# Three products of the 74-row key tile stacked into two of 128 and 94 rows, in a graph-attention and mixture-of-experts kernel

### Which function is being tuned?

```python
q, k, v = [(xn @ W).reshape(8, n, 256) for W in (Wq, Wk, Wv)]     # xn = layernorm(x)
a = einsum('hnd,hmd->hnm', q, k) / 16 + adj + adj
mask = adj == 0.0
a = where(mask, 0.0, softmax(where(mask, -1e6, a)))
x = x + einsum('hnm,hmd->hnd', a, v).transpose(1, 0, 2).reshape(n, 2048) @ Wout
x = x + moe(layernorm(x))      # 8 experts, top 2, 256 -> 1024 -> 256
```

### Which lines change?

With 54 = 128 - 74 (`MORE`) and 20 = 74 - 54 (`REST`), the last key tile is laid out so that the 74 rows of high x high, the 74 of high x low and the 74 of low x high (222 in all) stand in two matmuls: the first has 74 rows of high x high and 54 of high x low; the second has 74 rows of low x high and the 20 left of high x low. Columns 1354 to 1407 of the high `prow`, zero before, now hold a second copy of the high probabilities of the first 54 keys of the tile, and 20 columns of the low `prow` hold the other 20. VectorE writes the low part of `vo`'s last tile to `vo_low`, and three DMAs for each head put the rows in their places. `attend` waits for these DMAs (`vo_tail`) instead of `proj_lo`. Some semaphores of the routing are merged; their waits stay.

```diff
@@ turn (SyncE)
+                if t == 0:
+                    sp.wait_ge(s["proj_lo"], GROUPS * (h + 1))
+                    for dst, src in ((vo[TAIL:P, 0, T - 1, :], vo_low[0:MORE, :]), (vo[TAIL:TAIL + REST, 1, T - 1, :], vo_low[MORE:TAIL, :]),
+                                     (vo[0:TAIL, 1, T - 1, :], vo[0:TAIL, 0, T - 1, :])):
+                        sp.dma_start(dst, src).then_inc(s["vo_tail"], 16)
                 sp.wait_ge(s["p_hi"], i + 1)
...
@@ probs_hi (ScalarE)
-                copy(prow[:, 0, 0:N], prob[:, 0:N], 1.0).then_inc(s["p_hi"], 1)
+                copy(prow[:, 0, 0:N], prob[:, 0:N], 1.0)
+                copy(prow[:, 0, N:NP], prob[:, NP - P:N - REST], 1.0).then_inc(s["p_hi"], 1)
...
@@ probs_lo (VectorE)
+                V.tensor_copy(prow[:, 1, N:N + REST], prow[:, 0, N - REST:N])
                 V.tensor_tensor(prow[:, 1, 0:N], prob[:, 0:N], prow[:, 0, 0:N], ALU.subtract).then_inc(s["p_lo"], 1)
...
@@ group (VectorE)
+                if k == GROUPS - 1:
+                    V.scalar_tensor_tensor(vo_low, src[:, 3, :], scale, hi[:, 3, :], ALU.mult, ALU.subtract)
+                    hi, lo, src = hi[:, 0:3, :], lo[:, 0:3, :], src[:, 0:3, :]
                 V.scalar_tensor_tensor(lo, src, scale, hi, ALU.mult, ALU.subtract).then_inc(s["proj_lo"], 1)
...
@@ attend (TensorE)
-                    pe.wait_ge(s["proj_lo"], GROUPS * (h + 1))
+                    pe.wait_ge(s["vo_tail"], 48 * (h + 1))
...
-                for c, k in enumerate(rows):
-                    for b in range(2):
-                        last = M.matmul(out_ps, probT[0:k, i % 2, 0, c * P:(c + 1) * P], vo[0:k, b, c, :], start=c == 0 and b == 0, stop=False)
+                for c in range(T):
+                    for b in range(2 if c < T - 1 else 1):
+                        last = M.matmul(out_ps, probT[:, i % 2, 0, c * P:(c + 1) * P], vo[:, b, c, :], start=c == 0 and b == 0, stop=False)
                 last.then_inc(s["av_hi_done"], 1)
                 pe.wait_ge(s["turned_lo"], 16 * (i + 1))
-                for c, k in enumerate(rows):
-                    last = M.matmul(out_ps, probT[0:k, i % 2, 1, c * P:(c + 1) * P], vo[0:k, 0, c, :], start=False, stop=c == T - 1)
+                for c in range(T):
+                    k, part = (P, 0) if c < T - 1 else (TAIL + REST, 1)
+                    last = M.matmul(out_ps, probT[0:k, i % 2, 1, c * P:(c + 1) * P], vo[0:k, part, c, :], start=False, stop=c == T - 1)
```

More of the change, by code:

```diff
@@ L37 @@
 TAIL = N - (T - 1) * P
+MORE = P - TAIL
+REST = TAIL - MORE
 TP = T // 2
@@ L68 @@
 S_G = 2.0 ** 10
-assert BLOCKS == 4 * QUADS + 1
+assert BLOCKS == 4 * QUADS + 1 and PG[2][1] == 4
 MASKED = -1.0e6
@@ L137, in build @@
         wo_s = m.take(2 * DT * D, F16).rearrange("p (s f n) -> p s f n", s=2, f=DT)
+        vo_low = wo_s[:, 1, 0, :]
         wo_or_xs = m.take(2 * DT * D, F16)
@@ L247, in build @@
             tail_zero masks_made masks_ready pads_ready prob_pad
-            wo_free wo_loaded wo_hi proj_done proj_hi proj_lo
+            wo_free wo_loaded wo_hi proj_done proj_hi proj_lo vo_tail
             qk_done logits_done shift_ready exp_done p_hi p_lo turned_hi turned_lo av_hi_done av_done recip_ready norm_ready acc_done
@@ L252, in build @@
             gate_in wg_hi wg_lo gate_done glog_ready top8_ready idx_ready idxf_ready gap_ready expgap_ready den_ready gate1_ready
-            gate_ready onehot_ready chosen_ready rank_done countsi_ready padi_ready padf_ready ends_ready
-            base_e_ready slot_e_ready pick_ready slotf_ready sloti_ready rowf_ready blockf_ready
+            gate_ready onehot_ready chosen_ready rank_done countsi_ready padf_ready ends_ready
+            base_e_ready slot_e_ready slotf_ready sloti_ready rowf_ready blockf_ready
             row_hot_ready block_hot_ready block_id_ready token_done spare_ready token_ready
@@ L491, in _ @@
             pool.wait_ge(s["half_set"], 1)
-            gp.memset(prow[:, :, N:NP], 0.0).then_inc(s["prob_pad"], 1)
+            gp.memset(prow[:, 1, N + REST:NP], 0.0).then_inc(s["prob_pad"], 1)
             gp.memset(qT[:, :, :, N:QW], 0.0).then_inc(s["pads_ready"], 1)
@@ L974, in _ @@
             dve.wait_ge(s["countsi_ready"], 1)
-            V.tensor_scalar(padi, countsi, -P, None, ALU.bitwise_and).then_inc(s["padi_ready"], 1)
-            dve.wait_ge(s["padi_ready"], 1)
+            V.tensor_scalar(padi, countsi, -P, None, ALU.bitwise_and).then_inc(s["countsi_ready"], 1)
+            dve.wait_ge(s["countsi_ready"], 2)
             V.tensor_copy(padf, padi).then_inc(s["padf_ready"], 1)
@@ L984, in _ @@
             dve.wait_ge(s["slot_e_ready"], 1)
-            V.tensor_tensor(pick, one, slot_e.unsqueeze(1).to_broadcast([P, 2, T, E]), ALU.mult).then_inc(s["pick_ready"], 1)
-            dve.wait_ge(s["pick_ready"], 1)
+            V.tensor_tensor(pick, one, slot_e.unsqueeze(1).to_broadcast([P, 2, T, E]), ALU.mult).then_inc(s["slot_e_ready"], 1)
+            dve.wait_ge(s["slot_e_ready"], 2)
             V.tensor_reduce(slotf, pick, AX.X, ALU.add).then_inc(s["slotf_ready"], 1)
@@ L1208, in attend @@
                 out_ps = ps[:, O_BANK[t % 2], 0:D]
-                rows = [P if c < T - 1 else TAIL for c in range(T)]
                 pe.wait_ge(s["turned_hi"], 16 * (i + 1))
-                for c, k in enumerate(rows):
-                    for b in range(2):
-                        last = M.matmul(out_ps, probT[0:k, i % 2, 0, c * P:(c + 1) * P], vo[0:k, b, c, :], start=c == 0 and b == 0, stop=False)
+                for c in range(T):
+                    for b in range(2 if c < T - 1 else 1):
+                        last = M.matmul(out_ps, probT[:, i % 2, 0, c * P:(c + 1) * P], vo[:, b, c, :], start=c == 0 and b == 0, stop=False)
                 last.then_inc(s["av_hi_done"], 1)
                 pe.wait_ge(s["turned_lo"], 16 * (i + 1))
-                for c, k in enumerate(rows):
-                    last = M.matmul(out_ps, probT[0:k, i % 2, 1, c * P:(c + 1) * P], vo[0:k, 0, c, :], start=False, stop=c == T - 1)
+                for c in range(T):
+                    k, part = (P, 0) if c < T - 1 else (TAIL + REST, 1)
+                    last = M.matmul(out_ps, probT[0:k, i % 2, 1, c * P:(c + 1) * P], vo[0:k, part, c, :], start=False, stop=c == T - 1)
                 last.then_inc(s["av_done"], 1)
```

### What did one profiled run look like?

The page is one execution under the profiler, slowest core; times in us unless marked ns, Lnnn a source line. Parts: engine busy times, 40 slices in busy tenths (PEclk is TensorE's granted clock), DMA queues, the critical chain, the costliest instruction groups (busy, mean ns, idle before and its releaser), DMA issues.

```text
span 1076.7 us, 24125 instructions
## 1 busy us (share of the span) xinstructions
PE 1024.9 (95%) x9610; PEld 819.4 (76%) x9610; DVE 692.0 (64%) x1239; ACT 449.2 (42%) x696; POOL 317.2 (29%) x226
## 2 busy tenths in 40 slices
PE   5999999999999999999999999999999966999996
PEld 5767886788679766977697779777976745889995
DVE  6899547655674577457645764577456675666664
ACT  5454334433443454344434443444344371333442
POOL 1000053215322522252226222622320002455542
PEclk9999999999999999999999999999999976999998
DMA  9665827762877377536873776377457699744442
GB/s 346 238 107 111 142 79 155 145 137 86 155 149 130 114 138 150 140 100 128 147 147 95 132 155 145 86 146 144 115 143 118 104 331 344 151 76 75 76 76 30
DMA packets 307531, 150.37 MB, mean 140 GB/s; under 512 B 276608, under 2 KB 296310, under 8 KB 306272
## 3 DMA queue, kind: packets, MB, share of 16 engines
q1 hardware_dynamic: 297248, 124.46, 52.6%
q0 software_dynamic: 10176, 24.39, 9.3%
HBM read 56.96 MB, written 23.61 MB: 75 GB/s over the span
## 4 chain that ended last, share of the span: by engine, by line
PE 86%; DVE 5%; DMA 5%; issue 2%; ACT 1%; SPq 1%; POOLq 0%; POOL 0%; ACTq 0%; DVEq 0%
PE ps L1127 58%; PE ps L1213 18%; PE ps L1217 9%; DMA arena<-arena 4%; DVE arena L791 1%; ACT arena L592 1%; DVE arena L852 1%; DVE arena L814 1%; DMA arena<-yn_rows_dram,arena 1%; DVE arena L801 0%; DMA arena<-in_x_dram 0%; DMA out_dram<-arena 0%; PE ps L1289 0%; PE ps L1265 0%; SPq L351 0%
## 5 line engine op out<-in xcount | busy, mean ns | idle before, releaser
L1127 PE MATMUL ps<-arena 128*128 128x169 f16 (+7 forms) x6570 | 708.7, 269 | 15.2 <-DVE arena L852 4.5
L1127 PEld LDWEIGHTS ps<-arena 128*128 128x128 f16 (+1 forms) x6570 | 528.5, 99 | 180.6 <-issue 8.0
L1213 PE MATMUL ps<-arena 128*128 128x256 f16 (+1 forms) x1936 | 225.9, 272 | 0.3 <-DMA arena<-arena 0.3
L617 ACT ACTIVATE arena<-arena,shift 128x1354 f32<-128x1354 f32 x88 | 125.4, 1425 | 214.5 <-DVE arena L814 183.3
L1213 PEld LDWEIGHTS ps<-arena 128*128 128x128 f16 (+1 forms) x1936 | 189.1, 98 | 25.9 <-issue 0.6
L801 DVE CUSTOM_DVE_ANT_0 arena<-ps,arena 128x1354 f32<-128x1354 f32 x88 | 137.6, 1564 | 98.0 <-PE ps L1127 64.2
L814 DVE TENSOR_TENSOR arena<-arena 128x1354 f16<-128x1354 f32 x88 | 146.7, 1667 | 57.2 <-DMA arena<-arena 28.3
L510 POOL TENSOR_TENSOR arena<-arena,wscale 128x1024 f32<-128x1024 f32 x32 | 62.6, 1957 | 407.9 <-DMA arena<-in_L_ffn_W_dram 328.0
L592 ACT ACTIVATE arena<-ps 128x676 f16<-128x676 f32 (+4 forms) x132 | 99.5, 760 | 197.8 <-PE ps L1127 196.7
L592 ACT ACTIVATE arena<-arena 128x1354 f16<-128x1354 f32 (+4 forms) x134 | 143.1, 1083 | 85.7 <-DMA arena<-arena 78.8
L852 DVE SCALAR_TENSOR_TENSOR arena<-ps,arena 128x678 f16<-128x678 f32 (+3 forms) x120 | 108.8, 915 | 106.5 <-ACT arena L592 106.4
(11 more groups left out here) (136 smaller groups left out, 328.1 us busy)
## 6 DMA issues: line engine op xcount, KB each, us to landing
arena<-in_L_ffn_W_dram SPq DMA_DIRECT2D x32, 512.0 KB, 4.4
w_split_dram<-arena POOLq DMA_DIRECT2D x32, 512.0 KB, 5.1
arena<-w_split_dram SPq DMA_DIRECT2D x8, 2048.0 KB, 11.9
arena<-in_adj_dram SPq DMA_DIRECT2D x1, 4062.0 KB, 17.9
arena<-arena SPq DMA_TRANSPOSE x217, 3.7
arena<-in_L_gnn_Wk_dram SPq DMA_DIRECT2D x4, 512.0 KB, 6.4
arena<-in_L_gnn_Wq_dram SPq DMA_DIRECT2D x4, 512.0 KB, 9.0
arena<-in_L_gnn_Wv_dram SPq DMA_DIRECT2D x4, 512.0 KB, 12.1
```

The lines of the kernel that those rows point to most:

```text
L617: A.activation(prob[:, 0:N], logits, ACT.Exp, bias=shift[:], scale=1.0 / HALF, accum_out=col(sums, t)).then_inc(s["exp_done"], 1)
L1127: last = M.matmul(dst, lhs(a), rhs(b), start=start and n == 0, stop=stop and n == 2)
L1213: last = M.matmul(out_ps, probT[0:k, i % 2, 0, c * P:(c + 1) * P], vo[0:k, b, c, :], start=c == 0 and b == 0, stop=False)
```

### How long did it take before?

| what | value |
|---|---|
| time, median of 3 runs | 1075.57 us |
| profiled execution, its own time | 1078.7 us |
| profiled execution, span | 1076.7 us |
| TensorE busy | 1024.9 us (95%), 9610 matmuls |
| VectorE busy | 692.0 us (64%) |
| ScalarE busy | 449.2 us (42%) |
| granted TensorE clock, mean | 0.982 |
| chain that ended last: TensorE's share | 86% |
| of it `attend`, L1213 and L1217 | 18% and 9% |
| DMA transposes, median from issue to landing | 3.7 us |

### Faster or slower?

New time over old: 0.9916, so faster.

| | before | after |
|---|---|---|
| time, median | 1075.28 us (4 runs, 1074.06 to 1075.84) | 1066.72 us (4 runs, 1065.66 to 1068.42) |
| profiled execution, its own time | 1078.7 us | 1066.91 us |
| profiled execution, span | 1076.7 us | 1065.0 us |

The ratio is 0.9916, with a 95% interval of 0.9903 to 0.9929: 8.6 us faster. The two profiled executions lie 11.8 us apart, since that of before was 3.4 us above its median; what the traces show has to be read with that in mind.

What follows compares the result with a forecast made beforehand. The prediction took TensorE to set the time, with attention matmuls back to back. From 1075.6 us it took off 9.6 for 88 matmuls and added 0.4 given back, making 1066.4 us, range 1064.4 to 1069.6 us.

Steps and rivals of the forecast that it cites:

- A matmul costs 0.109 us whatever its rows, 9.6 us in all: In attend on TensorE: one 256-column matmul of 33 leaves each of 88 calls, 0.109 us each, 9.6 us saved.
- The additions lie off the path: Per tile, ScalarE and VectorE each get a short operation, some tenths of a us, with room in a 7 us tile.
- the 1 us that I put on them: At each head's start, three more DMA issues ahead of the first transpose, 0.34 us each, about 1 us.
- the slack of 3 us that I worked out: At a head's start, the delayed transpose lands near 378 us and attend began at 380.74 us, leaving about 3 us.
- 0.4 us given back, and 2 us at most, at the heads' starts: At the heads' starts, nothing or a few tenths per head given back: 0 to 2 us in all, 0.4 in the sum.
- one wait of 0.8 us in 630 us: Over 630 us of heads, TensorE was said to wait for another engine only once, for 0.8 us.
- The strongest way to the other side: At 8 heads' starts, late row moves or transposes idle TensorE 1.5 us each, 12 us, about 1078 us; slower had chance 0.03.

### Why was the prediction right, and where it was only right in sum?

The prediction was 1066.4 us, in 1064.4 to 1069.6 us; measured were 1066.72 us, 8.6 us faster (ratio 0.9916, 0.9903 to 0.9929). **The main cause is the one that it gave: each of the 88 calls of `attend`, the product of the probabilities with `vo`, has one matmul of 256 columns less, on an engine that hardly waits for another.** With one matmul put back into every call, and all other parts of the change left in, the kernel took 1076.45 us against 1076.31 us before.

*A matmul costs 0.109 us whatever its rows, 9.6 us in all: right.* The row that the prediction read gave only the mean of 22 matmuls, two of them with 74 rows; the runs show the rest. The 22 matmuls of a tile took 2.40 us and the 21 take 2.29 us, now with 128 and 94 rows where 74 stood, and the matmul of 74 rows that was put back took 0.11 us from its start to the next. Over 66 calls in the middle heads 7.56 us went with one matmul a call, 0.115 us each, and 6.85 us more with a second one. The Trainium skill, in TensorE: Matmul & The Clock Gate, section Back-to-back issue gap, gives columns / 2.4 + 2.5 ns at the full clock as the gap of an isolated matmul, which is an estimate of 109 ns for 256 columns. The trace agrees with this form: 2.40 us for 22 matmuls is 109 ns each, in a stream with a weight load for every matmul.

*The additions lie off the path: right, except at the end of the first head.* The copy of 54 columns lengthened ScalarE's work on a tile from 1.34 to 1.48 us and VectorE's copy of 20 columns mostly took 0.17 us. At the end of the first head both stand in the chain that TensorE waits for. With the matmul put back, so that TensorE had gained nothing, the wait there was 2.2 us against 1.6 before, and the stretch around it 10.88 us against 8.93, in one profile each. In an order without the wait at the end of the first head, the kernel with all additions took 1062.67 us and one with the matmul merely left out 1063.08 us. The issues of the row moves took 2.3 us at a head's start, not the 1 us that I put on them from one issue of 0.34 us; the slack of 3 us that I worked out held, and TensorE did not wait there.

*0.4 us given back, and 2 us at most, at the heads' starts: the step that missed, in place and in size.* It was given back elsewhere, where I had not looked. I took one wait of 0.8 us in 630 us as the whole of TensorE's waiting, and the stretch left out the end of the first head. There ScalarE and VectorE must write the head's last probabilities before VectorE empties the next projections from PSUM, and they can write them only when a transpose of 6.7 us has freed their one place. The wait of TensorE grew from 1.6 to 2.9 us: counted from the first call of `attend`, 1.0 us of that is TensorE's lead from the calls before and 0.25 us is a later release. After the longer wait the mean granted clock from 124 to 128 us was 0.61 where it had been 1.00, so that 24 matmuls took 3.29 instead of 1.94 us. From the ninth to the tenth call it took 2.45 us more than before. The last call, which waits for its own transpose, gave back 0.5 us more. Taking the wait at the first head's end away by a new order of ScalarE's and VectorE's work brought the changed kernel from 1067.70 (6 runs, 1066.11 to 1073.84) to 1062.67 us, and the kernel before only from 1076.38 to 1074.94 us. By these medians the wait cost the changed kernel 3.6 us more than the old one; by the stretch from the ninth to the tenth call, 4.50 against 1.79 us, it is 2.7 us more.

*What offset it.* The stage behind the attention took 202.7 to 204.9 us in all six profiles with 31 or 32 matmuls a call and 206.0 to 207.1 us in all three with 33. The change touches nothing in it but two merged semaphores of the routing, and they don't divide the profiles so: the kernels with the matmul merely left out have the old ones and took 203.8 and 204.2 us, the one with the matmul put back has the merged ones and took 206.0 us. That is 1.2 to 4.3 us which no step of the prediction had; it worked against what the waits took back. That the sum came within 0.3 us of the measured time is therefore luck in part. In the first two profiles, of before and after, 1.2 us of the 3.4 us there were clock (48 matmuls took 5.30 against 4.06 us) and 1.7 us one wait for a transpose. A second profile of the changed kernel had 5.30 us for these 48 matmuls too, so the clock's part need not be the change's. Why the wait was shorter or absent with fewer matmuls a call stays open; no run took it apart, and nine single profiles can mislead. Nor is it settled whether merely leaving the matmul out, with nothing added and in the old order (1069.78 us, ratio 0.9941, 0.9927 to 0.9955), is truly slower than the change, whose second set of runs gave 0.9930 (0.9905 to 0.9955): the two ran on different chips, each beside the kernel before.

The strongest way to the other side, 1.5 us of idle TensorE at each head's start and about 1078 us, did not come: there was no wait at any head's first call.

### What carries over to other kernels?

Where one engine has no waits in a loop, taking one instruction from each turn pays its issue spacing times the turns, and packing short contraction tails into fuller ones cost nothing measurable here, with the copies on other engines. But look at the edges of the loop too, at the few places where another chain sets the pace: what is saved before such a place can be lost there, and work added to that chain counts. A longer wait can cost more than its own length, through the clock of what runs behind it.

### What did the runs show of the hardware?

- TensorE's granted clock fell to its lower level after waits of 2.2 us and more at the end of the first head, not after 1.6 us, and how soon it fell differed between executions. The mean clock of the window 124 to 128 us was 1.00 after a wait of 1.6 us, 0.76 after 2.2 us, 0.77 after 2.5 us, 0.82 after 2.6 us, 0.61 after 2.9 us and 0.57 after 3.0 us. The wait itself takes part of the window, so the 24 matmuls behind it say more: 1.94 us after the wait of 1.6 us, 3.30 us after 2.2, 2.45 us after 2.5, 2.42 us after 2.6, 3.29 us after 2.9 and 3.31 us after 3.0 us. In the run with 2.6 us the stretch that follows, 128 to 132 us, was at 0.75, so that there more of the slow matmuls came later.
- An operation of VectorE with 20 columns can last as long as one of 1354. The timeline of the changed kernel:

```profile
378.77 2.12 POOL L522 TENSOR_TENSOR arena<-arena 128x1024 f16<-128x1024 f32 x1
...
379.37 1.55 DVE L823 COPY arena<-arena 128x20 f16<-128x20 f16 x1 [1.07 <-DMA arena<-arena]
380.84 1.55 DVE L824 TENSOR_TENSOR arena<-arena 128x1354 f16<-128x1354 f32 x1
```

It took 0.17 us in most of its 88 executions and at most 1.88 us; here it ended as GpSimd's operation ended, at 380.9 us. In the kernel before it was the subtraction of 1354 columns that took up to 3.37 us, and 1.56 us now in every tile, with the copy ahead of it, which takes the wait instead. The Trainium skill, in SBUF — State Buffer, section SBUF: two separate sides, says that VectorE and GpSimd share a pair of ports, and that whichever takes it first holds it for its whole instruction; the trace agrees in this case, where the copy of 20 columns ended 0.03 us after GpSimd's operation. The new copy therefore cost less than its 23.4 us of busy time: the subtraction's fell from 146.7 to 137.4 us.
